# Four graph layers on one core: head scores moved to TensorE, softmax steps split by unit, carries added by accumulating DMAs

### What does this kernel compute?

```python
edge_index = jnp.stack([src, dst])
# 0: weighted differences, summed by src
h = relu(layernorm(x)); x = x + segment_sum(weight[:, None] * (h[dst] - h[src]), src)
# 1: attention with 4 heads over the edges of each src
h = relu(layernorm(x))
hp = einsum('nf,hfo->hno', h, w)
a_src = einsum('hnf,f->hn', hp, fc_w[0, :32]); a_dst = einsum('hnf,f->hn', hp, fc_w[0, 32:])
e = leaky_relu(a_src[:, src] + a_dst[:, dst] + fc_b[0], 0.2)
e = exp(e - segment_max(e.T, src).T[:, src])
att = e / segment_sum(e.T, src).T[:, src]
x = x + segment_sum(att[:, :, None] * hp[:, dst, :], src).mean(axis=0) + bias
# 2: an MLP on [h[src], h[dst], edge_attr], maximum by dst
h = relu(layernorm(x)); x = x + maximum(segment_max(mlp(h[src], h[dst], edge_attr), dst), h)
# 3: degree-normalised sum by dst
h = relu(layernorm(x)); x = x + in_deg**-.5 * segment_sum((out_deg**-.5 * h)[src], dst)
```

### What was edited?

1. Head scores: instead of a product of 1792 columns and a reduction on DVE for each chunk, PE turns the rows (`transpose`), ACT copies them, PE multiplies them with a block-diagonal `u_blocks`, and DVE copies the few scores one unit later. `H4` holds the normed rows densely.
2. `own_score`, the masks (`base4`, ...) are made ahead of the neighbours' scores; bias, leaky ReLU and the forward maximum go by unit (`finish_scores`), the reciprocals by chunk in `weigh`.
3. `PS` is stored to `x1_table` without carries; the carries of the one row in each partition that is marked are added in DRAM with an accumulating indirect DMA, and to `PS` in SBUF after the stores. The same for layer 1's result (two accumulating DMAs in place of gather, add, two scatters).
4. Last loop: the three operations on marked rows go to a loop of their own behind `nodes_done`, beside the last scatter; the squares of the layer norms go to ACT.
5. The last two `dst_chunk`s of layer 0 come after the masks and first one-hots of the counting loop.

```diff
+            def add_rows(table, rows, data):
+                return pool.indirect_dma_start(table, bass.IndirectOffsetOnAxis(ap=rows, axis=0), data, None,
+                                               compute_op=ALU.add)
             pool.wait_ge(x1_stored, 64)
+            pool.wait_ge(fix_ready, 1)
+            add_rows(x1_table, fix_x1_row[:, 0:1], fix[:, :]).then_inc(fix_done, 16)
+            pool.wait_ge(fix_done, 16)
             pool.wait_ge(idx4_ready, 1)
...
-            pool.wait_ge(fix_ready, 1)
-            gather(fix[:, 0:F], x2s_table[0:EP, :], fix_row[0][:, 0:1]).then_inc(fix_got, 16)
             pool.wait_ge(fix_ready, 2)
-            scatter(x2s_table, fix_row[0][:, 1:2], fix[:, 0:F]).then_inc(fix_done, 16)
-            scatter(x2_table, fix_row[0][:, 2:3], fix[:, 0:F]).then_inc(fix_done, 16)
-            pool.wait_ge(fix_done, 32)
+            add_rows(x2s_table[0:EP, :], fix_row[0][:, 0:1], fix[:, 0:F]).then_inc(fix_done, 16)
+            add_rows(x2_table, fix_row[0][:, 2:3], fix[:, 0:F]).then_inc(fix_done, 16)
+            pool.wait_ge(fix_done, 48)
...
+            def square(n):
+                take(act, cen_ready)
+                nc.scalar.activation(sqr[:, 0:n, :], cen[:, 0:n, :], ACT.Square).then_inc(sqr_ready, 1)
...
+                    square(C)
+                    spread(facx[b], b, sameD, c)
                     root(C)
-                    spread(facx[b], b, sameD, c)
+                    square(NC)
                     root(NC)
...
+            def scores(u, side, rows, n):
+                take(pe, heads_ready)
+                blocks = [(j, min(j + 4, n)) for j in range(0, n, 4)]
+                for half in range(2):
+                    for q, (j0, j1) in enumerate(blocks[half * 4:half * 4 + 4]):
+                        t = nc.tensor.transpose(past_ps[half][0:(j1 - j0) * F, q * P:(q + 1) * P],
+                                                rows[:, j0:j1, :].rearrange("p c f -> p (c f)"), ident[:, :])
...
+                    t = nc.tensor.matmul(y_banks[u % 2][:, j0 * H:j1 * H], qT[q // 4][0:k, (q % 4) * P:(q % 4 + 1) * P],
+                                         u_blocks[0:k, side, 0:j1 - j0, :].rearrange("p c h -> p (c h)"),
+                                         start=True, stop=True, skip_group_check=True)
+                t.then_inc(score_ready, 1)
...
+            for b in range(2):
+                dst_chunk(b, CHUNKS - 2 + b, TURNS - 1)
...
                                                PS[:, t0 - 1:t0, f] if q else 0.0, ALU.mult, ALU.add)
                 link(ins)
+                dve.sem_inc(x1_ready, 1)
+                link(v.tensor_copy(idx4_i[:, t0:t1], PS[:, t0:t1, F]))
             link(v.tensor_tensor_scan(wholeS[:, :], sameS[:, :], onesT[:, :], 1.0, ALU.mult, ALU.mult))
             carries(ALU.add, PS[:, T - 1, 0:F], wholeS[:, T - 1:T], F)
-            for q in range(4):
-                t0, t1 = q * 98, (q + 1) * 98
-                for f in range(F):
-                    ins = v.scalar_tensor_tensor(out=PS[:, t0:t1, f], in0=wholeS[:, t0:t1], scalar=carry[:, f:f + 1],
-                                                 in1=PS[:, t0:t1, f], op0=ALU.mult, op1=ALU.add)
-                link(ins)
-                dve.sem_inc(x1_ready, 1)
-            link(v.tensor_copy(idx4_i[:, :], PS[:, :, F]))
+            link(v.tensor_scalar(lastS[:, :], PS[:, :, F + 3], 1.0, None, ALU.mult))
             find_fixes(0, lastS[:, :], wholeS[:, :], hist4[:, :], PS[:, :, F + 1])
...
+            link(v.tensor_scalar(fix[:, 0:F], carry[:, :], marked[:, 0:1], None, ALU.mult))
...
+            dve.sem_inc(fix_ready, 1)
+            dve.sem_inc(idx4_ready, 1)
+            dve.wait_ge(x1_stored, 64)
+            for f in range(F):
+                ins = v.scalar_tensor_tensor(out=PS[:, :, f], in0=wholeS[:, :], scalar=carry[:, f:f + 1],
+                                             in1=PS[:, :, f], op0=ALU.mult, op1=ALU.add)
...
-            def heads_dot(side, h_ap, dst_ap):
-                link(v.tensor_tensor(prod, h_ap.unsqueeze(2).to_broadcast([P, C, H, F]),
-                                     u_heads[:, side, :, :].unsqueeze(1).to_broadcast([P, C, H, F]), ALU.mult))
-                link(v.tensor_reduce(dst_ap, prod.rearrange("p c h f -> p h c f"), AX.X, ALU.add))
...
+            def finish_scores(c0, c1):
+                t0, t1 = c0 * C, c1 * C
+                e = a_dst[:, :, t0:t1]
+                link(v.scalar_tensor_tensor(out=e, in0=e, scalar=fcb_sb[:, 0:1], in1=own_score[:, :, t0:t1], op0=ALU.add,
+                                            op1=ALU.add))
+                link(v.scalar_tensor_tensor(out=e, in0=e, scalar=0.2, in1=e, op0=ALU.mult, op1=ALU.max))
+                over_heads(lambda h: v.tensor_tensor_scan(fore[:, h, t0 + 1:t1 + 1], base4[:, t0:t1],
+                                                          a_dst[:, h, t0:t1], fore[:, h, t0:t0 + 1], ALU.add, ALU.max))
...
-            link(v.reciprocal(denom, denom))
-            link(v.scalar_tensor_tensor(out=a_dst, in0=denom, scalar=1.0 / H, in1=a_dst, op0=ALU.mult, op1=ALU.mult))
...
             def weigh(c):
-                rows = G4[:, bass.ts(c, C), 0:F]
+                own, att = denom[:, :, bass.ts(c, C)], a_dst[:, :, bass.ts(c, C)]
+                link(v.reciprocal(own, own))
+                link(v.scalar_tensor_tensor(out=att, in0=own, scalar=1.0 / H, in1=att, op0=ALU.mult, op1=ALU.mult))
+                rows = H4[:, bass.ts(c, C), :]
...
                 dve.sem_inc(row8_ready, 1)
-                link(v.tensor_tensor(best, R8[:, cols, :], per_row(markD[:, cols], C), ALU.mult))
-                link(v.tensor_reduce(fix_c[:, 0:F], best.rearrange("p c w -> p w c"), AX.X, ALU.add))
-                link(v.tensor_tensor(fix[:, 0:F], fix[:, 0:F], fix_c[:, 0:F], ALU.add))
...
             dve.sem_inc(nodes_done, 1)
             carries(ALU.add, segx[1][:, :, C], wholeD[:, T - 1:T], F)
+            with dve.Fori(0, CHUNKS) as c:
+                cols = bass.ts(c, C)
+                link(v.tensor_tensor(best, R8[:, cols, :], per_row(markD[:, cols], C), ALU.mult))
+                link(v.tensor_reduce(fix_c[:, 0:F], best.rearrange("p c w -> p w c"), AX.X, ALU.add))
+                link(v.tensor_tensor(fix[:, 0:F], fix[:, 0:F], fix_c[:, 0:F], ALU.add))
```

More of the change, by code:

```diff
@@ L81, in build_gnn @@
         edge_id = sb("edge_id", [P, T])
-        u_heads = sb("u_heads", [P, 2, H, F])
+        u_blocks = sb("u_blocks", [P, 2, 4, H])
+        block4 = sb("block4", [P, 4])
         fcb_sb = sb("fcb_sb", [P, 1])
@@ L111, in build_gnn @@
         starter = sb("starter", [2, F])
+        fix_x1_row = sb("fix_x1_row", [P, 1], I32)
+        marked = sb("marked", [P, 1])
         head_i = sb("head_i", [P, 1], I32)
@@ L214, in build_gnn @@
         PS = over(xs_flat, 0, [P, T, RW])
-        G4 = then(xs_flat, [P, T, RW])
+        H4 = over(xs_flat, taken[0], [P, T, F])
+        G4 = over(xs_flat, T * RW, [P, T, RW])
         X3 = HD
@@ L336, in build_gnn @@
         GROUPS = [(0, 4), (4, 8), (8, 12), (12, 14)]
+        SCORE_UNITS = [(c, c + 2) for c in range(0, CHUNKS - 2, 2)] + [(CHUNKS - 2, CHUNKS - 1), (CHUNKS - 1, CHUNKS)]
         PRIME = 16
@@ L442, in _ @@
             pool.wait_ge(nodes_init, 16)
+            pool.wait_ge(spare_clear, 16)
             for c in range(CHUNKS):
@@ L699, in _, with copy_heads @@
                         root(C)
-            root(2 * C, TURNS + 13)
-            root(C, 2)
+            def copy_heads(n):
+                for half, rows in enumerate((min(n, 16), n - 16)):
+                    if rows > 0:
+                        full, part = rows // 4, rows % 4
+                        take(act, turned)
+                        if full:
+                            t = nc.scalar.activation(qT[half][:, 0:full * P], past_ps[half][:, 0:full * P], ACT.Copy)
+                        if part:
+                            t = nc.scalar.activation(qT[half][0:part * F, full * P:(full + 1) * P],
+                                                     past_ps[half][0:part * F, full * P:(full + 1) * P], ACT.Copy)
+                        t.then_inc(copied, 1)
+            for n in [2 * C] * TURNS + [(c1 - c0) * C for c0, c1 in SCORE_UNITS]:
+                root(n)
+                copy_heads(n)
             take(act, e_ready)
@@ L789, in _ @@
         def _(pe):
[L790 removed]
+            pe.wait_ge(consts_iota, 8)
             pe.wait_ge(consts_dve, 1)
@@ L879, in _ @@
             take(pe, w_ready)
-            for side in range(2):
-                t = nc.tensor.matmul(hid_ps[:, (side + 1) * P:(side + 2) * P], fcw_wide[:, side, :], w_turned,
-                                     start=True, stop=True, skip_group_check=True)
+            for h in range(H):
+                t = nc.tensor.matmul(hid_ps[:, P + 2 * h:P + 2 * h + 2], w_wide[:, h, :, :].rearrange("o c f -> o (c f)"),
+                                     fcw_sb[:, :], start=True, stop=True, skip_group_check=True)
```

(161 more changed lines are left out.)

58 lines of the change are left out of this document (28 added, 30 removed).

### What does the profiler show before the change?

The page is one execution under the profiler, slowest core; times in us unless marked ns, Lnnn a source line. Parts: engine busy times, 40 slices in busy tenths (PEclk is TensorE's granted clock), DMA queues, the critical chain, the costliest instruction groups (busy, mean ns, idle before and its releaser), DMA issues. The chain is left out here.

```text
span 4837.4 us, 41854 instructions
## 1 busy us (share of the span) xinstructions
PE 1517.9 (31%) x10560; PEld 1149.6 (24%) x10560; DVE 2969.1 (61%) x7494; ACT 766.1 (16%) x1449; POOL 3282.2 (68%) x3172
## 2 busy tenths in 40 slices
PE   7735513546545540000004445336555000000000
PEld 2212202545545540000003444224443000000000
DVE  8947745888888887995446242157775888860000
ACT  1001112323323320000001111024443000000000
POOL 0067776777777771887762777777775777747777
PEclk9967756878878875555555555566665555555555
DMA  6121141111111112000000000012111111110000
GB/s 247 45 96 26 28 144 38 42 39 41 42 39 42 41 35 123 11 12 13 13 12 10 25 24 24 24 42 56 54 52 46 54 58 57 55 37 13 13 13 12
DMA packets 151641, 216.98 MB, mean 45 GB/s; under 512 B 56970, under 2 KB 129554, under 8 KB 149394
## 3 DMA queue, kind: packets, MB, share of 16 engines
q1 hardware_dynamic: 46770, 147.28, 8.7%
q0 software_dynamic: 100672, 54.93, 6.6%
q10 hardware_dynamic: 4032, 12.85, 0.7%
HBM read 119.83 MB, written 111.05 MB: 48 GB/s over the span
## 5 line engine op out<-in xcount | busy, mean ns | idle before, releaser
L384 POOL DMA_INDIRECT XS<-x_table,idx_i x784 | 882.1, 1125 | 355.1 <-issue 236.0
L384 POOL DMA_INDIRECT got<-x_table,dst_i x392 | 383.8, 979 | 379.2 <-DMA x_table<-XS 247.9
L387 POOL DMA_INDIRECT x_table<-put,row_i x392 | 407.5, 1040 | 221.9 <-issue 123.3
L384 POOL DMA_INDIRECT XS<-x2s_table,kept x392 | 412.8, 1053 | 124.3 <-issue 124.3
L387 POOL DMA_INDIRECT out_dram<-XS,kept x392 | 379.8, 969 | 168.7 <-issue 127.2
L384 POOL DMA_INDIRECT got<-aug_table,src_i x392 | 395.8, 1010 | 134.8 <-issue 119.2
L387 POOL DMA_INDIRECT pay_table<-put,XS x392 | 405.0, 1033 | 119.5 <-issue 119.5
L796 PE MATMUL carry_ps<-ident,ends 128*32 128x128 f32 x8 | 3.0, 371 | 1435.2 <-PEq L344 1435.2
L869 PE MATMUL J_ps<-hot_lo,hot_hi 128*128 128x392 f16 x1584 | 362.9, 367 | 245.5 <-DVE hot_lo L1288 245.5
L796 PEld LDWEIGHTS carry_ps<-ident,ends 128*32 128x32 f32 x8 | 0.8, 102 | 1436.1 <-issue 1436.1
L901 PE MATMUL J_ps<-XS 128*128 128x196 f16 x1584 | 184.5, 280 | 435.1 <-PEq L344 434.7
(11 more groups left out here) (375 smaller groups left out, 4878.6 us busy)
## 6 DMA issues: line engine op xcount, KB each, us to landing
XS<-key_rows SPq DMA_DIRECT2D x99, 256.0 KB
x_table<-XS SPq DMA_DIRECT2D x1, 14112.0 KB, 34.9
aug_table<-XS SPq DMA_DIRECT2D x1, 14112.0 KB, 38.2
HD<-in_x_dram SPq DMA_DIRECT2D x2, 6272.0 KB, 22.0
x_table<-in_x_dram SPq DMA_DIRECT2D x1, 12544.0 KB, 54.4
XS<-x_table,idx_i POOLq DMA_INDIRECT x784, 2.4
XS<-x_table SPq DMA_DIRECT2D x28, 448.0 KB, 3.2
out_dram<-XS ACTq DMA_DIRECT2D x28, 448.0 KB, 2.6
```

The lines of the kernel that those rows point to most:

```text
L384: return pool.indirect_dma_start(dest, None, table, bass.IndirectOffsetOnAxis(ap=rows, axis=0))
L387: return pool.indirect_dma_start(table, bass.IndirectOffsetOnAxis(ap=rows, axis=0), data, None)
```

### What were the times without the change?

| what | value |
|---|---|
| time, median of 3 runs (lowest to highest) | 4844.37 us (4843.0 to 4847.21) |
| the profiled execution: its time / its span | 4839.16 / 4837.4 us |
| POOL busy / DVE busy / PE busy / ACT busy | 68% / 61% / 31% / 16% of the span |
| indirect DMAs on POOL | 3136 in eight passes, means from 969 to 1125 ns, and about 0.3 us between two |
| chain that ended last | the last scatter alone (POOL, line 387), followed back to 4322.85 us |
| last loop on DVE, one chunk | 4259.41 to 4279.97 us and 4279.97 to 4299.94 us |
| in it, POOL waits for a buffer (DVEq L1840) | 20.8 us, 14 times |
| marked rows in it (start of L1851 to start of L1859) | 4268.05 to 4270.12 us |
| squares (L1033) in it, 448 and 896 columns | 0.63 and 1.10 us |
| ACT's root of 14 columns in it: busy, and the gap on DVE around it | 0.21 us, 0.54 us |
| DVE idle while `G4` rows come, 2080 to 3200 us | 156.9 us |

### Did it help?

The kernel now needs 2.8% less time.

The changed kernel takes 4710.86 us (4704.87 to 4714.46) against 4845.24 us (median of four runs of each): ratio 0.9722, 95% interval 0.9709 to 0.9734, some 134 us less. The forecast was 4746 us, range 4722 to 4772, so the gain was about a third larger than the sum had it. The profiled execution has a span of 4703.1 us against 4837.4 us.

The account below looks back on a forecast made before the run. GpSimd issuing row DMAs was taken as the bound, VectorE counting only where GpSimd waits between passes or for buffers; 31 + 30 + 32 - 5 + 3 + 8 = 99 us less gave 4746 us, range 4722 to 4772.

Parts of the forecast that it names:

- the other head scores: Neighbours' gather: moving these scores off VectorE was put at nothing, since VectorE was already idle under the gather.
- The carry additions: Gap before the neighbours' gather: 38.8 us of these additions were to leave it, part of the 31 us taken off.
- Gap ahead of the neighbours' gather: GpSimd's 96.9 us gap: carries leave; finding marked rows (about 8 us) and an accumulating DMA (3 us) enter; 31 us off.
- The fear that such DMAs land in tens of microseconds: Between passes: three accumulating DMAs at 35 us each would eat the whole gain, giving about 4850 us; no chance stated.
- Gap ahead of layer 1's scatter: GpSimd's 98.6 us gap: own scores move ahead, reciprocal shrinks to one chunk, masks and others mostly leave; 30 us off.
- Last loop: VectorE sets it at 20.3 us a chunk, GpSimd's gathers about 18.8; 19.1 us times 28 gives 32 us less.
- The 5 us for the last scatter: Last scatter: the moved loop of marked rows was to disturb it by perhaps 5 us, a loss.
- Layer 1's carries: Carries of layer 1, now without the gather: 3 us less.
- The masks ahead of layer 0's last two chunks: Layer 0: making masks before its last two chunks was to save about 8 of a 15.6 us wait.

### Why was the prediction wrong on the size?

The direction was right; the measured gain of 134 us lies outside the range; the sum was 99 us. Item by item the sum had 13.6 us too much (10.1 us of it in layer 0), and it lacked 44.4 us in the neighbours' gather and 10.4 us in layer 1's scatter, less 6.2 us that layer 2's stretch took: together the 35 us.

**The step that failed: "the other head scores lie under the gather, where VectorE was already idle: nothing".** It is the main cause of the miss, and the largest single cause of the gain. GpSimd's gather of the neighbours' rows went from 591.7 to 547.3 us, 44.4 us, with the same 392 DMAs and the same 119 us between them. The premise behind it was that VectorE counts only where GpSimd waits for it between passes or for a buffer. VectorE's idle time there (173.6 us of waiting for rows; the 156.9 us of the table leave out the last two, shorter units) said only that VectorE did not set the pace. It did not say that its work cost GpSimd nothing: a row DMA that starts beside a VectorE operation with two SBUF inputs does not end until about 0.8 us after it, and lasts up to 2.56 us in place of 0.94 us. Shown by runs: in the old kernel, with nothing changed but the head weights read from PSUM, the products lasted the same 2.02 us, the gather fell to 524.5 us, and the kernel took 4772.94 us in place of 4841.66 us. In the new kernel with the scores alone put back on VectorE, the gather rose to 618.6 us and the kernel took 4762.85 us against 4705.23 us. So the move of the scores to TensorE is worth nearly 60 us, although their time on VectorE was hidden.

The Trainium skill, "SBUF — State Buffer", section "Who interferes with whom", says that a VectorE instruction with two SBUF inputs contends with a GpSimd instruction that reads SBUF, since the second input comes through a read interface that both share. The trace agrees: these indirect DMAs take their row numbers from an SBUF tile, and they hang beside two-input operations and not beside reductions. The same section tells of a probe in which `tensor_tensor` did not stall DMAs, and infers that descriptor generation needs only the write interface; for these indirect DMAs the 67.2 us measured decide otherwise.

**A cost that the sum did not have.** The carry additions were counted as gone from the gap (38.8 us) and not as moved under the gather. There 32 of them, two SBUF inputs each and back to back for 26.4 us, held the first row DMA for 22.2 us. With one factor read from PSUM that DMA took 1.0 us and the kernel 4679.77 us in place of 4705.23 us. The gain hidden in the scores (66.9 us of delay beside the old products) less the 21.3 us that this row lasted over its 0.94 us gives the 44.4 us seen, within 1.2 us.

**Gap ahead of the neighbours' gather: right.** Forecast 31 us less, measured 30.9 us (96.9 to 66.1 us). The accumulating DMA takes 2.1 us and 1.8 us more until it is awaited, where 3 us were put in. The fear that such DMAs land in tens of microseconds, 35 us for each, had no ground here: the three landed 3.5, 3.1 and 3.0 us after their start.

**Gap ahead of layer 1's scatter: right.** Forecast 30 us less, measured 29.0 us (98.7 to 69.7 us).

**Last loop: the sum right by luck, its mechanism half wrong.** Forecast 32 us less in the loop and 5 us lost in the last scatter, together 27 us; measured 4.6 + 18.7 = 23.3 us in the loop and 3.2 us in the scatter, together 26.5 us, so two errors of 8 to 9 us cancelled. The forecast had VectorE's chain setting the loop afterwards too. From chunk to chunk it took 20.3 us before and 19.5 us after, but of these 19.5 us VectorE waited 1.3 us for rows (34.5 us in 27 chunks). GpSimd's gathers, without a wait for a buffer and at 19.4 us a chunk, set it from there on. The forecast had them at 18.8 us; of the 16 us that this makes, 9 us are DMAs that lasted longer beside VectorE's operations, now placed otherwise (48.0 us in all over their shortest time, against 39.1 us before). The gain came mostly at the end: VectorE stood one chunk behind the last gather instead of two, so the wait ahead of the last scatter fell from 41.5 to 22.8 us. With the marked rows alone put back in the loop the kernel took 26.6 us more (4731.8 against 4705.23 us), less than the 57 us that their 2.05 us in each of 28 chunks would cost if VectorE set everything. With the squares alone back on VectorE it took 4699.14 us against 4705.23 us, which is not told apart: that part of the change bought nothing that these runs can tell. The 5 us for the last scatter did not come; it was 3.2 us shorter.

**Small terms.** Layer 1's carries gave 1.1 us, not 3. The masks ahead of layer 0's last two chunks shortened one wait from 15.6 to 10.8 us and brought nothing: the scatter of layer 0 ended 2.1 us later than before. The first gather started 3.5 us later (267.7 against 264.2 us), and the 784 DMAs of the gather by `src` and the scatter lasted 3.4 us longer in all; together they outweigh the 4.8 us. With the scores alone back on VectorE, and their preparation with them, the first gather started at 264.3 us.

**Open.** Layer 1's scatter got 10.4 us shorter and was so in every kernel with the changed `weigh` (517.7 to 521.4 us, against 530.1 and 530.8 us without); no run isolated it. By overlap, 6 us of it lie beside the product that fills `put` (14.8 us of delay before, 8.8 us after), and the shortest DMA of the pass fell from 963 to 954 ns. Layer 2's stretch was 6.2 us longer in the profile compared, which is within what it varies by from kernel to kernel.

### What carries over to other kernels?

Where GpSimd issues indirect DMAs back to back, list VectorE's operations with two SBUF inputs beside them, and its `tensor_scalar`s (see the last section), and count what the DMAs last beyond their shortest time. VectorE's idle time is no sign that its work is free. Reading one of two inputs from PSUM freed the row DMAs at no cost to VectorE but one small copy (67 us and 21.6 us of the gather here). A loop in which a second engine follows close behind (here 18.8 us a chunk, then 19.4, against 20.3 us) gives back only the slack up to it, and the rest of a gain there lies in the tail behind the last chunk.

### What did the runs show of the hardware?

- A row DMA issued by GpSimd (0.94 us) that starts under a two-input VectorE operation on SBUF ends 0.81 to 0.83 us after it beside the products, centrings and scalings, and 0.70 to 0.87 us after it over all such operations; under a reduction, or a product of the same 2.02 us with one input in PSUM, it keeps 0.94 us. In the eight profiles together 868 row DMAs started more than 0.06 us into a `scalar_tensor_tensor` of 896 columns with over 0.3 us of it left, and all were held; of 601 that started so in a reduction of 896 or 1792 columns none was.
- Two inputs are not the only way to hold a row DMA: the one at 2138.27 us in the kernel before started 0.17 us into the `tensor_scalar` of line 1538, one SBUF input and 392 columns, and ended 0.82 us after it, and 19 of 19 that started well inside a `tensor_scalar` of 784 columns were held in the same way. In the gather these cost little (0.2 us in the kernel before).
- One that is already under way is not lengthened when such an operation begins: the DMA of 2165.58 us, released at the end of line 1031's operation, still took its 0.8 us although line 1033's began 0.03 us later. A DMA that starts together with such an operation is not lengthened either: beside the bias addition of 1.13 us in the last loop, 21 of 27 rows started within its first 0.03 us and took 0.94 us.
- Between two-input operations that follow each other without a wait a row DMA did not get in once in 22 us, while the accumulating DMA just ahead of it was held by only 0.5 us.
- The Trainium skill, "Perfetto Trace Analysis", section "GPSIMD Engine Instruction", advises taking GpSimd's times from start to start rather than from reported spans. Here both agree: the lengths of whole passes, from first start to last end, moved by what the summed spans did (44.4 us and 44.4 us; 67.2 us and 67.3 us).
- An accumulating indirect DMA of 128 rows took GpSimd 1.6 us against 0.94 us for a plain one (2.1 us beside the carry additions), landed 3.0 to 3.5 us after its start, and was awaited for 1.7 to 1.8 us more.
